# A graph layer over an 8192x8192 matrix: adj loaded in four partition groups and turned on VectorE, plain fp32 products

## What was changed

Row blocks are 1024 rows, in two halves of 512; a piece is 256 rows by 1024 columns, 1 MB, in seven slots in the first reading and five in the second. A piece that is only summed (N) is loaded with whole rows of 1024 elements. A piece that is contracted (C) is loaded by four DMAs, one for each group of 32 partitions: group `a` holds columns `a*256` to `a*256+255` of all 256 rows, so that one VectorE transpose of 32x32 squares puts 128 columns on the partitions. There is no `hi`, `lo`, `s_hi` or `s_lo`. A unit is 512 rows by 1024 columns: eight plain fp32 products against `sup`, which is now the scaled LayerNorm of x; the product with W comes at the finish of a row (`gnn_WT`). The diagonal's 1 is added to adj in place; row sums of C pieces are spread over the groups and brought together by a product with a 0/1 matrix (`same_q`). `sw` is read back in the same grouped layout, as 512 B runs, and turned by VectorE. Loops are unrolled. Four softmax tiles follow the second reading instead of six.

```diff
-            def load(n, slot, K, J):
-                sp.dma_start(a_ring[:, slot], a_rows[K][:, :, bass.ds(J * CH, CH)]).then_inc(a_in[slot], 16)
+                if p.kind == "N":
+                    src = adj[r0:r0 + PR, p.J * BK:(p.J + 1) * BK].rearrange("(t p) c -> p t c", p=P)
+                    sp.dma_start(raw[:, p.slot, :].rearrange("p (t c) -> p t c", c=BK), src).then_inc(a_in[p.slot], 16)
+                else:
+                    for a in (0, 2, 1, 3):
+                        c0 = p.J * BK + a * WC
+                        src = adj[r0:r0 + PR, c0:c0 + WC].rearrange("(u q) c -> q u c", q=Q)
+                        sp.dma_start(raw[Q * a:Q * (a + 1), p.slot, :].rearrange("q (u c) -> q u c", c=WC), src)\
+                            .then_inc(a_in[p.slot], 16)
...
-                        ins = pe.transpose(turned[h][:, at:at + P], a_ring[:, n % RING, t, col:col + P], ident[:, :])
...
-                    pe.matmul(into[:, :], sh[:, col:col + P], mov_hi, start=opens, stop=False, skip_group_check=True)
-                    pe.matmul(into[:, :], sh[:, col:col + P], mov_lo, start=False, stop=False, skip_group_check=True)
-                    ins = pe.matmul(into[:, :], sl[:, col:col + P], mov_hi, start=False, stop=closes,
-                                    skip_group_check=True)
+                for w in range(NW):
+                    ins = pe.matmul(acc[b][:, :], sup[:, u.J * NW + w, :], turned[:, u.m % 2, w, :],
+                                    start=(u.first and w == 0), stop=(u.last and w == NW - 1), skip_group_check=True)
...
-                act.activation(hi[:, 2 * (m % 2) + h, :], turned[h][:, :], ACT.Copy).then_inc(hi_done, 1)
...
-                for t in range(2):
-                    ins = act.activation(junk[:, t * CH:(t + 1) * CH], a_ring[:, c.n % RING, t, :], ACT.Copy,
-                                         accum_out=part[:, t, bass.ds(lin(c.J, RING, g), 1)])
+                for u in range(ACT_U):          # ACT_U = 5 of the 8 runs of 256; N pieces: one of 1024
+                    ins = act.activation(junk_of(u), raw[:, p.slot, u * WC:(u + 1) * WC], ACT.Copy,
+                                         accum_out=part_c[:, p.K % 2, UP * (2 * p.h + p.r) + u, p.J:p.J + 1])
...
-                dve.tensor_tensor(lo[:, slot, :], turned[h][:, :], hi[:, slot, :], ALU.subtract).then_inc(lo_done, 1)
+            def turn(p):
+                if p.m >= 2:
+                    dve.wait_ge(mm_done, p.m - 1)
+                dve.transpose(turned[:, p.m % 2, :, p.r * PR:(p.r + 1) * PR].rearrange("p w (u q) -> p u w q", q=Q),
+                              raw[:, p.slot, :].rearrange("p (u w q) -> p u w q", u=UP, q=Q)).then_inc(piece_v, 1)
...
-                    ins = pe.transpose(bank_a[:, t * D:(t + 1) * D], row_st[:, t * P:(t + 1) * P], ident[:, :])
+                    ins = pe.matmul(bank_d[:, t * D:(t + 1) * D], row_st[:, t * P:(t + 1) * P], gnn_WT[:, :],
+                                    start=True, stop=True)
...
+            for r in range(FB):
+                pe.wait_ge(swt_done, r + 1)
+                if r >= 4:
+                    pe.wait_ge(ot_done, r - 3)
+                for w in range(NW // 2):
+                    ins = pe.matmul(acc[r % 4][:, :], M_sb[:, w, :], sw_t[:, r % 4, w, :],
+                                    start=(w == 0), stop=(w == NW // 2 - 1))
+                ins.then_inc(blk_done, 1)
```

More of the change, by code:

```diff
@@ L21 @@
 from collections import namedtuple
-from contextlib import ExitStack, contextmanager
+from contextlib import ExitStack
 import concourse.bass as bass
@@ L34 @@
 D = 128
-CH = 512
-T4 = CH // P
-RING = 4
+T4 = 4
+BK = 1024
+HB = 512
+PR = 256
+AG = 4
+WC = BK // AG
+Q = 32
+UP = PR // Q
+NW = WC // Q
+SLOTS = 7
+SLOTS2 = 5
+ACT_U = 5
 H = 8
@@ L49 @@
 DECAY_MIN = -1.0e4
-Chunk = namedtuple("Chunk", "n m J k last")
-Seg = namedtuple("Seg", "rounds chunks")
+Piece = namedtuple("Piece", "n slot prev landed kind K h r J m")
+Unit = namedtuple("Unit", "m K h J first last bank")
 class Steps:
@@ L87, in spread @@
     return [v for _, _, v in sorted(marks)]
-def plan_first_reading(blocks):
-    plan, n, m = [], 0, 0
-    groups = blocks // RING
-    for K in range(blocks):
[L96 to L120, removed]
@@ L123, in plan_second_reading, with __init__, piece @@
[L123 to L146, removed]
+class Ring:
+    def __init__(self):
+        self.n, self.held, self.count = 0, {}, {}
+    def piece(self, slots, at, kind, K, h, r, J, m):
+        slot = at % slots
+        self.count[slot] = self.count.get(slot, 0) + (64 if kind == "C" else 16)
+        p = Piece(self.n, slot, self.held.get(slot), self.count[slot], kind, K, h, r, J, m)
+        self.held[slot] = self.n
+        self.n += 1
+        return p
@@ new lines, in plan_first_reading @@
+def plan_first_reading(blocks, ring):
+    plan, m = [], 0
+    for K in range(blocks):
+        sums = [("N", h, r, J) for J in range(K + 1, blocks) for h in range(2) for r in range(2)]
+        below = [("C", h, J) for J in range(K) for h in range(2)]
+        row = []
+        for item in sums[:2] + spread(below, sums[2:]) + [("C", h, K) for h in range(2)]:
+            if item[0] == "N":
+                _, h, r, J = item
+                row.append((None, [ring.piece(SLOTS, ring.n, "N", K, h, r, J, None)]))
+            else:
+                _, h, J = item
+                u = Unit(m, K, h, J, J == 0, J == K, (2 * K + h) % 4)
+                row.append((u, [ring.piece(SLOTS, ring.n, "C", K, h, r, J, m) for r in range(2)]))
+                m += 1
+        plan.append(row)
+    return plan, m
@@ L149, in gnn_slice_ffn, with plan_second_reading @@
+def plan_second_reading(blocks, ring, m):
+    plan, at = [], 0
+    for f in range(2, 2 * blocks):
+        I, h = blocks - 1 - f // 2, f % 2
+        for J in range(I + 1, blocks):
+            u = Unit(m, I, h, J, J == I + 1, J == blocks - 1, (f + 2) % 4)
+            plan.append((f, u, [ring.piece(SLOTS2, at + r, "C", I, h, r, J, m) for r in range(2)]))
+            m, at = m + 1, at + 2
+    return plan, m
 def gnn_slice_ffn(nc, x, adj, gnn_W, W_fx, b_fx, W_x, b_x, W_slice, b_slice, temperature, in_w, conv_w,
@@ L151, in gnn_slice_ffn @@
     N = x.shape[0]
-    BL = N // CH
+    NB = N // BK
+    FB = N // HB
     TILES = N // P
[L154 to L165, removed]
-    SLICE_LAST = TILES + 4
[L167 to L177, removed]
+    ring = Ring()
+    first_plan, m1 = plan_first_reading(NB, ring)
+    n1 = ring.n
+    second_plan, m2 = plan_second_reading(NB, ring, m1)
+    n2 = ring.n
+    U2 = len(second_plan)
+    last_unit = {0: -2, 1: -1}
+    for i, (f, u, _) in enumerate(second_plan):
+        last_unit[f] = i
+    TAIL = T4
+    STEP0 = 2
+    IN_STEP = TILES - TAIL
+    tile_steps = [[] for _ in range(U2)]
+    for k in range(IN_STEP):
+        tile_steps[STEP0 + k * (U2 - STEP0) // IN_STEP].append(k)
+    SLICE_LAST = TILES + 4
+    LATE = TILES - 8
     with ExitStack() as ctx:
@@ L255, in gnn_slice_ffn @@
         out_bc = sb("out_bc", [P, 1])
+        b_xT = sb("b_xT", [HD, H])
         sw_dram = nc.dram_tensor("sw_dram", [N, HG], F32, kind="Internal").ap()
[L260 to L267, removed]
+        a_in = [sem(f"a_in{i}") for i in range(SLOTS)]
+        piece_a = sem("piece_a")
+        piece_v = sem("piece_v")
+        diag_done = sem("diag_done")
         mm_done = sem("mm_done")
@@ L274, in gnn_slice_ffn @@
         logits_in = sem("logits_in")
+        late_in = sem("late_in")
+        xp_landed = [sem(f"xp_landed{i}") for i in range(2)]
         x_landed = [sem(f"x_landed{i}") for i in range(2)]
@@ L540, in _ @@
-            load_x(2 * BL - 1)
+            load_xp(0)
+            load_xp(1)
+            for K, row in enumerate(first_plan):
+                if 1 <= K < NB - 1:
+                    wait_step(sp, prep_v, "stats", K - 1)
+                    load_xp(K + 1)
+                if K == W_ROW:
+                    load_w(0)
+                    load_w(1)
+                for u, pieces in row:
+                    for p in pieces:
+                        load(p)
+                    if u and u.m in load_after:
+                        load_w(load_after[u.m])
@@ new lines, in _ @@
+            load_x(0)
+            load_x(1)
+            for i, (f, u, pieces) in enumerate(second_plan):
+                for p in pieces:
+                    load(p)
+                for g in range(2, FB):
+                    if last_unit[g - 2] + 6 == i:
+                        load_x(g)
+            for g in range(2, FB):
+                if last_unit[g - 2] + 6 >= U2:
+                    load_x(g)
+            for r in range(SLOTS2):
+                load_sw(r)
+            sp.wait_ge(mm_done, m2)
@@ L543, in _ @@
+            for dst, src in late_tiny:
+                sp.dma_start(dst, src).then_inc(late_in, 16)
             for q in range(LATE, TILES):
@@ L650, in _ @@
             ins.then_inc(set_t.sem, 1)
             for h in range(H):
```

(215 more changed lines are left out.)

782 lines of the change are left out of this document (307 added, 475 removed).

## The computation

```python
def gnn(x, adj, W):                       # x 8192x128, adj 8192x8192 (256 MiB), W 128x128, all fp32
    A_hat = adj + eye
    d = sum(A_hat, axis=1) ** -0.5
    return relu((d[:, None] * A_hat * d[None, :]) @ (x @ W.T))

x = x + gnn(layernorm(x), adj, W)
# a slice layer: softmax weights sw (8192 x 8 heads x 64 slices) from layernorm(x), one small
# token mixer over the 64 slices, and its result spread back over the rows by sw
x = x + ffn(layernorm(x))
```

## The kernel as it stood

| what | value |
|---|---|
| three runs, median (lowest to highest) | 1786.99 us (1786.55 to 1790.57) |
| profiled execution, span of core 0 | 1790.0 us |
| TensorE matmul busy | 1502.0 us (84%) |
| VectorE busy | 1289.7 us (72%) |
| ScalarE busy | 1231.7 us (69%) |
| GpSimd busy | 550.5 us (31%) |
| moved by DMA | 446.55 MB, mean 249 GB/s |
| 0 to 940 us: matmul busy, DMA share, rate | 702.6 us, 0.90, 298 GB/s |
| 940 to 1612 us: the same | 660.4 us, 0.73, 212 GB/s |
| 1612 to 1698 us (the mixer): the same | 59.1 us, 0.25, 89 GB/s |
| 1698 to 1790 us (last blocks): the same | 80.0 us, 0.54, 172 GB/s |

### One profiled run, no edit

How to read it: one execution, slowest core, us unless ns; L and a number is a source line. 1 busy time by engine, 2 the same in 40 slices (tenths; PEclk the granted TensorE clock), 3 DMA queues, 4 the chain that set the end, 5 groups by cost and what they waited for, 6 DMA issues and landing times.

```text
span 1790.0 us, 27772 instructions
## 1 busy us (share of the span) xinstructions
PE 1502.0 (84%) x8602; PEld 1242.0 (69%) x8602; DVE 1289.7 (72%) x1825; ACT 1231.7 (69%) x3027; POOL 550.5 (31%) x499
## 2 busy tenths in 40 slices
PE   3243456788898889999998999999999999996797
PEld 2133355677677778778886788888888888883586
DVE  4555567778787787887877878777876776865554
ACT  3555577788788778777884777777777777765153
POOL 1000011122222222222222455555555554544011
PEclk9866778999999999999999999999999999997699
DMA  8999999999998888777786777777777777743173
GB/s 270 356 331 332 361 313 350 336 339 343 315 320 284 280 273 276 240 236 230 218 261 183 209 224 223 223 227 215 217 219 226 221 226 213 219 145 118 54 231 122
DMA packets 235480, 446.55 MB, mean 249 GB/s; under 512 B 9545, under 2 KB 27081, under 8 KB 235361
## 3 DMA queue, kind: packets, MB, share of 16 engines
q1 hardware_dynamic: 229328, 426.18, 75.7%
q0 software_dynamic: 6032, 18.90, 2.8%
HBM read 424.07 MB, written 20.97 MB: 249 GB/s over the span
## 4 chain that ended last, share of the span: by engine, by line
PE 58%; DVE 14%; DMA 12%; ACT 9%; issue 5%; POOL 2%; SPq 0%; ACTq 0%; DVEq 0%; POOLq 0%
PE turned L569 20%; DMA a_ring<-in_adj 12%; PE acc L584 10%; PE acc L586 9%; PE acc L585 9%; DVE lo L1019 5%; ACT xns L859 4%; ACT hi L845 3%; PE bank_b L708 2%; DVE part L1023 2%; DVE lnx L1123 1%; PE bank_c L702 1%; ACT s_hi L851 1%; PE bank_c L701 1%; PE bank_c L700 1%
## 5 line engine op out<-in xcount | busy, mean ns | idle before, releaser
L1019 DVE TENSOR_TENSOR lo<-turned,hi 128x1024 fp32r<-128x1024 f32 x544 | 658.7, 1222 | 316.9 <-ACT hi L845 315.7
L569 PE MATMUL turned<-ident,a_ring 128*128 128x128 f32 x4352 | 589.3, 280 | 224.9 <-DMA a_ring<-in_adj 178.7
L569 PEld LDWEIGHTS turned<-ident,a_ring 128*128 128x128 f32 x4352 | 520.2, 144 | 331.4 <-DMA a_ring<-in_adj 160.4
L845 ACT ACTIVATE hi<-turned 128x1024 fp32r<-128x1024 f32 x544 | 548.9, 1018 | 238.9 <-PE turned L569 238.5
L1409 POOL TENSOR_TENSOR s_lo<-sup,s_hi 128x512 fp32r<-128x512 f32 x256 | 331.1, 1294 | 988.3 <-ACT s_hi L851 988.3
L584 PE MATMUL acc<-hi,s_hi 128*128 128x512 f32 x1024 | 455.1, 444 | 2.9 <-issue 2.0
L586 PE MATMUL acc<-hi,s_lo 128*128 128x512 f32 x1024 | 412.0, 402 | 0.0
L585 PE MATMUL acc<-lo,s_hi 128*128 128x512 f32 x1024 | 410.9, 401 | 0.0
L859 ACT ACTIVATE xns<-a_ring 128x512 bf16<-128x512 f32 x512 | 316.8, 622 | 77.9 <-DMA a_ring<-in_adj 70.7
L1023 DVE TENSOR_REDUCE part<-a_ring 128x2 f32<-128x1024 f32 (+1 forms) x256 | 304.1, 1212 | 65.1 <-DMA a_ring<-in_adj 65.0
L586 PEld LDWEIGHTS acc<-hi,s_lo 128*128 128x128 f32 x1024 | 197.8, 193 | 45.2
(11 more groups left out here) (221 smaller groups left out, 935.4 us busy)
## 6 DMA issues: line engine op xcount, KB each, us to landing
a_ring<-in_adj SPq DMA_DIRECT2D x376, 1024.0 KB, 6.0
a_ring<-sw_dram SPq DMA_DIRECT2D x16, 1024.0 KB, 5.7
sw_dram<-sw POOLq DMA_DIRECT2D x55, 256.0 KB, 5.5
x_in<-in_x SPq DMA_DIRECT2D x32, 256.0 KB, 7.1
out_x<-expd POOLq DMA_DIRECT2D x16, 256.0 KB, 2.9
sw<-in_L_ffn_hy_in_w SPq DMA_DIRECT2D x9, 256.0 KB, 8.0
sw_dram<-sw SPq DMA_DIRECT2D x9, 256.0 KB, 2.0
sw<-in_L_ffn_hy_out_w SPq DMA_DIRECT2D x4, 256.0 KB, 8.6
```

The lines of the kernel that those rows point to most:

```text
L569: ins = pe.transpose(turned[h][:, at:at + P], a_ring[:, n % RING, t, col:col + P], ident[:, :])
L845: act.activation(hi[:, 2 * (m % 2) + h, :], turned[h][:, :], ACT.Copy).then_inc(hi_done, 1)
L1019: dve.tensor_tensor(lo[:, slot, :], turned[h][:, :], hi[:, slot, :], ALU.subtract).then_inc(lo_done, 1)
```

## Measured

The edit cost 0.69% of the run time.

The changed kernel takes 1798.96 us (median of five runs, 1797.67 to 1803.56), the kernel before 1786.99 us (1781.24 to 1790.57). The ratio is 1.0069, with a 95% interval of 1.0049 to 1.0089: slower by 0.7%, though TensorE has 268 us less to do and ScalarE 572 us.

A forecast was written before the change was run, and what follows sets the result against it. The prediction took DMA to bound the first reading and TensorE the second. From 1787 us it took 90 (second reading), 40 (first) and 10 (last blocks), about 1647, stated as 1640; range 1520 to 1800 us.

The forecast's parts named there:

- The first reading: First pass over adj: DMA sets it, contracted part 580 us plus 335 us, near 900 with the start; 40 us saved.
- if a 1 KB packet costs about two thirds of 95 ns: Contracted loads in the first reading: 1 KB packets at about two thirds of 95 ns, so that part takes 580 us.
- the contracted part at 1 KB a run 580 us: First reading: 151 MB of contracted pieces in runs of 1 KB take 580 us; 580 is a time, not a label.
- the mean of 95 ns: Kernel before, first reading: cost of one packet of the hardware DMA queue, 95 ns at a mean of 1.86 KB.
- The way to the other side: DMA in the first reading: 95 ns whatever packet size, 147,000 packets take 870 us, reading 1200, kernel near 1940; slower 0.12.
- The second reading: Second pass over adj: TensorE limits; products 392 us, softmax tiles 138, finishes and hiccups 50 make 580; 90 us saved.
- VectorE: VectorE's work: loses 659 us of subtraction, gains 256 transposes of 128x2048 at 2.3 us, 590 us, staying below TensorE.
- The last stages: After the second reading: mixing keeps its 85 us; last 16 blocks go from 4.5 to about 4 us each, 10 us saved.

## Review

### Why the prediction was wrong

**The main cause.** The forecast was 1640 us, and the kernel got slower instead. The changed kernel loads each contracted 1 MB piece of adj by four DMAs that each reach 32 of the 128 partitions. With these in the stream the queue moved 234 to 245 GB/s between 300 and 1050 us, though the DMA engines were full (a share of 0.94 to 1.10). With the same number of DMAs, the same sizes and the same 1 KB runs, but each spread over all 128 partitions, the kernel took 1561.27 us instead of 1798.96. In the traces the first reading shrank from 1072.8 to 831.6 us; the second was 569.0 and 568.2 us, the rest 159.8 and 160.0 us. Those two kernels also read adj in another order, but with runs of 4 KB over the same rows of adj the two ways to spread the partitions are 234 us apart as well (1545.06 and 1779.02 us). That one property costs 238 us and turns a gain of 13% into a loss of 0.7%.

The Trainium skill has a rule for this on its page "SBUF — State Buffer", section "Door 1: The DMA port swizzle (why `[64,N]` ≈ `[32,N]`)": partitions 0 to 63 sit on the same 8 of SBUF's 16 DMA ports as 0 to 31, and 64 to 127 on the other 8. This case agrees that 64 partitions are no better than 32: with two DMAs a piece, to partitions 0 to 63 and 64 to 127, the kernel took 1871.46 us, against 1798.96 with four DMAs of 32. The section has 64 partitions 4% faster than 32; here the kernel was 72 us slower with them, and no run shows why. The same page of the Trainium skill, section "Can I just issue two DMAs to hit both halves?", says that two DMAs at once, one to each half, measured only 6% over a single one. This case agrees that alternating between the halves doesn't reach the rate of all partitions: the change's order 0, 2, 1, 3 moved 237 GB/s between 500 and 700 us, and one DMA to all partitions 328 in the same window. That the ports are the mechanism is the page's statement; the runs show only how the time depends on the partitions.

**The first reading: the step that failed.** The prediction gave it 900 us by "if a 1 KB packet costs about two thirds of 95 ns": the contracted part at 1 KB a run 580 us, the rest 335 us (together 915, rounded down). It took 1072.8 us. The prediction put the whole price of the new loads on the run length and nothing on the partitions that a DMA reaches. The run length is nearly free: runs of 4 KB instead of 1 KB were worth 17 us with all partitions in one DMA (1562.11 to 1545.06) and 20 us with 32 partitions (1798.96 to 1779.02, the latter a single run). The price that it left out was 238 us. In the forecast's own measure, busy time of the engines for one packet of the queue: two thirds of 95 is 63 ns; measured were 0.960 x 16 x 1801.6 / 365408 = 76 ns in the changed kernel and 0.822 x 16 x 1559.8 / 365408 = 56 ns with the same packets spread over all partitions. So the guess for short runs was even on the dear side, and the term for the partitions was missing. The diff showed `raw[Q * a:Q * (a + 1)]`, a destination of 32 partitions, and 411 of the 426 MB behind the mean of 95 ns were loads of 1 MB to 128 partitions, which could not price it. What would have shown the gap is to ask for each term not only how many bytes and packets move but whether the row it rests on has the same shape on both sides.

**The way to the other side.** The prediction's strongest way to a slower kernel was that a packet costs 95 ns whatever its size, for 1940 us. The direction came true and the mechanism didn't: with 1 KB packets in the same number the kernel took 1561 us where DMAs reached all partitions. The range went up to 1800 us and so held the measured 1799, but that is luck: no term of the sum put anything there.

**The second reading: right.** It was said to be set by TensorE and to go from 670 to 580 us, 56 units of eight products at 7.0 us plus the softmax tiles. It went from 668.8 to 569.0 us, with TensorE busy for 527 of them. Products follow one another every 0.86 us, where 0.87 was estimated: in the trace of the changed kernel two weight loads 0.43 us apart belong to one. It stayed at 567 to 569 us in every kernel whose contracted pieces came in quarters or whole, and only the slow halves stretched it to 589.1 us. The DMA was full here too, at 240 GB/s, and it didn't matter: the products waited for nothing but the last column scale, 2.7 us.

**VectorE: right.** 2.3 us was forecast for a transpose of 128x2048 and 590 us for all; 2.30 and 584 us were measured.

**The last stages: right in direction, a size off.** The forecast kept the mixing stage at 85 us and took 10 us off the last 16 blocks, by 4.5 to about 4 us each. From the last row sum to the first product or transpose of the last blocks the kernel before took 85.4 us and the changed one 87.6; the last blocks went from 91.3 to 72.2 us, 5.7 to 4.5 us each. So the blocks gave 19 us and the two stages together 17.

**Other reasons, ruled out.** SyncE's queue shows an issue every 1.3 us and 18% of the chain that ended last. With a quarter of the contracted loads of the first reading issued by ScalarE's queue instead, the kernel took 1807.01 us: no gain. And with as many DMAs of the same size, each over all partitions, the same queue issued one every 0.72 us. TensorE's granted clock was 0.71 of full speed on average between 300 and 500 us, where it was 0.93 in the kernel before, and TensorE was busy for only 91 of the 200 us. That is an effect of the late loads and not the cause: with one DMA of 1 MB over all partitions the same window shows 0.85 and 146 us, and only the loads had been changed.

The sum that holds: 1790.0 (before) + 128.3 (first reading) - 99.8 (second) - 16.9 (rest) = 1801.6 us in the traces.

### What to carry to other kernels

Price a load by the partitions that one DMA reaches as well as by its bytes and runs, and take the price from a row with the same span. Splitting the loads by partition groups to save the transposes cost 238 us here, more than the 226 us that the rest of the change was worth (1786.99 to 1561.27 us). No run shows a kernel with both the fast loads and the elements in the right places. When the DMA share is near 1 and the GB/s fall, look at the shape of the transfers before their amount: here it was the shape. When an engine is relieved, read from each stage whether it was the limit there: here 268 us less of TensorE were worth 100 us in one reading and, behind the slow loads, nothing in the other.

### What the runs showed of the hardware that was not expected

- Contracted pieces by DMAs to 32 partitions: 237 GB/s between 500 and 700 us; to 64 partitions: 231 GB/s; to all 128, by one DMA of 1 MB a piece in the same 1 KB runs: 328 GB/s. Summed pieces, always to all 128 partitions, share the queue in all three, so the 32 partitions alone are slower than 237: 16 such DMAs of 256 KB issued in 20.95 us are 200 GB/s, an estimate from one stretch of the queue's timeline.
- The 335 GB/s of the kernel before, with 2 KB runs, was no ceiling of the queue: between 300 and 500 us it moved 332 GB/s, and with 1 KB runs over all partitions 351. The ring also has seven slots instead of four; how much of the difference comes from that wasn't tried.
- Four DMAs of 256 KB cost nothing against one of 1 MB (1561.27 and 1562.11 us), so long as each reaches all partitions.
- The loads that had not changed suffered with the others: the 1 MB loads of the summed pieces landed 15.0 us after their issue beside loads in quarters, 11.6 us beside the same loads over all partitions.
- Cutting a run from 4 KB to 1 KB cost 17 to 20 us over some 268 MB of loads, about 1%.
